# The last strip of a core's own adjacency rows: four transposed loads in place of TensorE turns

## The chip, the cores and the metric

The kernel runs on the 8 cores of one Trainium2 chip. Each core computes 512 of the 4096 output rows; no core sends anything to another. The metric is the device time of the slowest core, in microseconds (us). Of the kernel before there are three timed runs: 438.48, 438.65 and 440.14 us, with a median of 438.65 us.

## What is computed

`adj` is a 4096 x 4096 matrix in float32 and `x` is 4096 x 128. The reference is, cut to what matters:

```
h  = relu(layernorm(x))
x  = x + adj @ (exp(-evals * t)[:, None] * (adj.T @ h))      # diffusion
h  = relu(layernorm(x))
w  = where(adj < 1, exp(-(1/adj - 1)**2 / (2 * 0.5**2)), 0)
x  = x + w @ (h @ W + B)                                     # messages
```

A core needs all of `adj` by columns for `adj.T @ h`, all of it again by rows for the second product (every row's new `x` is needed for `h`), and its own 512 rows once more for the messages.

## The kernel before

**Units.** The work is a list of 272 units (`UNITS`, from `stream()`), and every engine walks this list by hand-written tables that say at which unit each helper step stands. A unit is a block of 128 partitions x 1024 values of `adj`, 512 KB. There are three kinds. A *spectrum* unit `(f, i, q)` multiplies row tile `i`, strip `q` of 1024 columns, into `adj.T @ h`; there are four segments `f` of 32 units, one a strip, and segment 3 works on the last strip (units 104 to 139 with the units in between). A *diffuse* unit `(m, g)` multiplies a transposed block of row chunk `m` into the second product; chunk 0 is the core's own 512 rows. A *message* unit uses the weights `w` for the own rows.

**A split unit on the engines.** Most units are multiplied in three parts. ScalarE (ACT) rounds the block to `hi` (line 683), VectorE (DVE) subtracts it to get the rest, `lo` (line 813), and TensorE (PE) runs six matmuls of 512 columns: two pairs with the moving `hi` (lines 903 and 904), then two with the moving `lo` (line 909). `hi` has 5 buffers and `lo` has 3, so VectorE can be at most three units ahead of TensorE. Until the segments end (unit 139, `H_END`), two of the three `lo` buffers lie in the tails of `s_hi` and `s_lo`; after it they are `more_lo`, and the first uses of the new places wait until TensorE has done with unit 139. A few units are "whole": TensorE multiplies them unsplit (line 896).

**Loads.** SyncE (SP) issues every load in the order of the units, into 10 buffers `raw` and, after the segments, 2 more, `more_raw` (line 569). Before each it waits until the buffer's earlier unit has been split (line 507) or used (line 513).

**Own rows.** The own 512 rows come in their natural layout, as row tiles 0 to 3 of the segments. `own`, 16 groups of 128 x 1024, holds them transposed; groups 4q to 4q+3 come from strip q. For each of the 16 units in `KEPT`, TensorE turns the raw block with 8 transposes of 128 x 128 into PSUM (line 924), and ScalarE (line 630; VectorE once) copies the result to `own`. In the last three segments the turn stands ahead of the unit before, and the copy 5 units after. A load into a buffer whose block is turned waits for the turn too (line 564). The own groups serve as diffuse units of chunk 0: groups 0 to 11 between the spectrum units, groups 12 to 15 as units 152 to 155, which ScalarE reads from 250.57 us on. Later they are turned in place into the weights `w`, by steps on VectorE (lines 795, 801, 807) and ScalarE (669 to 679). Until the first segment ends, groups 12 to 15 hold `h`.

**Memory.** Tensors are placed one behind the other in each partition. `node_hi` and `node_lo`, the two parts of `h`, are needed until the segments end; what is placed behind them lies over their memory:

```
    h2 = sb("h2", [P, TILES, C + 1])
    more_raw = sb("more_raw", [P, MORE_RAW, UNIT])
    more_lo = sb("more_lo", [P, LO - 1, UNIT], F32R)
    s_hi = sb("s_hi", [P, TILES - len(WHOLE_K), C], F32R)
```

`h2` takes 32 x 129 x 4 = 16,512 bytes of a partition, 128 more than a multiple of 256. All ahead of it is a multiple of 1024, so `more_raw`, `more_lo`, `s_hi`, `s_lo`, `s_whole`, `lo_slot` and `work` start 128 bytes behind a multiple of 256.

Of the kernel before, what the change touches and what calls it, by code (L numbers as in the profile page):

```python
# [8 lines left out]
F32 = mybir.dt.float32  # L9
F32R = mybir.dt.float32r  # L10
# [10 lines left out]
P = 128  # L21
N = 4096
C = 128
TILES = N // P
BLOCK = 4
ROWS = BLOCK * P
CHUNKS = N // ROWS
# [4 lines left out]
PIECES = 2  # L32
UNIT = PIECES * BANK
PARTS = BLOCK // PIECES
STRIPS = N // UNIT
GROUPS = TILES // PIECES
# [4 lines left out]
LO = 3  # L41
# [8 lines left out]
SPECTRUM, DIFFUSE, MESSAGE = "spectrum", "diffuse", "message"  # L50


def stream():


    units = []
    for f, (bank, count) in enumerate(SEGMENTS):
        for at, i in enumerate(TILE_ORDER[f]):
            units += [(SPECTRUM, f, i, q) for q in range(bank // PIECES, (bank + count) // PIECES)]
            if (f, at) in OWN_EARLY:  # L60
                units.append((DIFFUSE, 0, OWN_EARLY.index((f, at))))
    early = len(OWN_EARLY)
    units += [(DIFFUSE, 1, g) for g in range(early)]
    units += [(DIFFUSE, 0, g) for g in range(early, GROUPS)]
    units += [(DIFFUSE, 1, g) for g in range(early, GROUPS)]
    for m in range(2, CHUNKS):
        for g in range(GROUPS):
            units.append((DIFFUSE, m, g))
            if g == 9 and m in MESSAGES_IN:
                units += [(MESSAGE, MESSAGES_IN[m], q) for q in range(PARTS)]  # L70
    units += [(MESSAGE, m, q) for m in range(len(MESSAGES_IN), CHUNKS) for q in range(PARTS)]
    return units
# [19 lines left out]
UNITS = stream()  # L92
AT = {unit: u for u, unit in enumerate(UNITS)}
SEG_END = [AT[SPECTRUM, f, TILE_ORDER[f][-1], (bank + count) // PIECES - 1] for f, (bank, count) in enumerate(SEGMENTS)]
# [2 lines left out]
OWN_AT = [AT[DIFFUSE, 0, g] for g in range(GROUPS)]  # L97
LAST = CHUNKS - 1

KEPT = [u for u, unit in enumerate(UNITS) if unit[0] == SPECTRUM and unit[2] < BLOCK]  # L100
KEPT_BY_DVE = (1,)

KEEP_BANKS = ((2, 0, 6), (2,), (2,), (2,))
# [3 lines left out]
def is_own(u):  # L107
    return UNITS[u][0] == DIFFUSE and UNITS[u][1] == 0
# [35 lines left out]
MORE_RAW = 2  # L144
# [47 lines left out]
def tail_at(m):  # L192


    u = CHUNK_END[m]
    if m == LAST:
        return {step: u + 2 for step in ("copy", "add", *LN_LAGS, "centre")} | {"turn": u + 1}
    if m in (0, LAST - 1):
        return {"copy": u + 5, "turn": u + 2, "add": u + 6, "stats": u + 7, "aggr": u + 7, "ln": u + 11, "exp": u + 11,
                "nr1": u + 11, "nr2": u + 11, "rstd": u + 12, "shift": u + 12, "centre": u + 16}  # L200
    steps = {"copy": u + 5, "turn": u + 3, "add": u + 8, "centre": u + 24}
    return {step: u + 9 + lag for step, lag in LN_LAGS.items()} | steps


def keep_at(n):


    u = KEPT[n]
    first = UNITS[u][1] == 0
    steps = {"turn": u if first else u - 1, "act": None, "dve": None}  # L210
    if n in KEPT_BY_DVE:
        return steps | {"dve": u + 1}
    return steps | {"act": u + 1 if first else u + 5}
# [7 lines left out]
def weights_at():  # L221


    ended = [[("spec", f, SEG_END[f] + 4, SEG_END[f] + 14) for f in range(len(SEGMENTS))], []]
    found, start = [], 0
    for g in range(GROUPS):
        u = max(OWN_AT[g] + 4, start + WEIGHT_SPACE)
        while True:
            span = u + WEIGHT_LAGS["mask"]
            free = [k for k in range(LANES) if all(end < u or span < begin for _, _, begin, end in ended[k])]  # L230
            if free:
                break
            u += 1
        lane = free[-1]
        before = max((e for e in ended[lane] if e[3] < u), key=lambda e: e[3], default=None)
        ended[lane].append(("weights", g, u, span))
        found.append({step: u + lag for step, lag in WEIGHT_LAGS.items()} |
                     {"lane": lane, "before": before and before[:2]})
        start = u
    return found, ended  # L240
# [10 lines left out]
TAIL_AT = [tail_at(m) for m in range(CHUNKS)]  # L251
KEEP_AT = [keep_at(n) for n in range(len(KEPT))]
WEIGHT_AT, IN_LANES = weights_at()
# [8 lines left out]
def build_program():  # L262
    nc = bass.Bass("TRN2", target_bir_lowering=False, dynamic_dma_scratch_size=256)
    adj_nat = nc.dram_tensor("adj_nat", [STRIPS, TILES, P, UNIT], F32, kind="ExternalInput").ap()
    adj_t = nc.dram_tensor("adj_t", [LAST, GROUPS, P, UNIT], F32, kind="ExternalInput").ap()
    x_in = nc.dram_tensor("x_in", [CHUNKS // 2, P, 2 * BLOCK, C], F32, kind="ExternalInput").ap()
    evals = nc.dram_tensor("evals", [P, TILES], F32, kind="ExternalInput").ap()
    t_in = nc.dram_tensor("t_in", [P, 1], F32, kind="ExternalInput").ap()
# [6 lines left out]
    def sb(name, shape, dtype=F32):  # L275
        return ctx.enter_context(nc.sbuf_tensor(name, shape, dtype))

    def sem(name):
        return ctx.enter_context(nc.semaphore(name))
# [4 lines left out]
    own = sb("own", [P, GROUPS, UNIT])  # L284
# [3 lines left out]
            nc.sbuf_tensor("node_lo", [P, TILES, C], F32R) as node_lo:  # L288
        pass

    h2 = sb("h2", [P, TILES, C + 1])

    more_raw = sb("more_raw", [P, MORE_RAW, UNIT])

    more_lo = sb("more_lo", [P, LO - 1, UNIT], F32R)

    s_hi = sb("s_hi", [P, TILES - len(WHOLE_K), C], F32R)
    s_lo = sb("s_lo", [P, TILES - len(WHOLE_K), C], F32R)
# [29 lines left out]
    evals_here = sem("evals_here")  # L328
    w_here = sem("w_here")
    raw_here = [sem(f"raw_here{i}") for i in range(RAW + MORE_RAW)]  # L330
    own_turned = sem("own_turned")
    dve_kept = sem("dve_kept")
    act_kept = sem("act_kept")
# [2 lines left out]
    unit_used = sem("unit_used")  # L336
# [13 lines left out]
    h_ready = sem("h_ready")  # L350
# [54 lines left out]
    def tiles_of(tensor, half):  # L405

        count = BLOCK // HALVES
        return tensor[:, half * count:(half + 1) * count, :]
# [10 lines left out]
    def keep_bank(n):  # L419

        banks = KEEP_BANKS[UNITS[KEPT[n]][1]]
        return banks[n % len(banks)]
# [6 lines left out]
    def raw_of(u):  # L429

        slot = RAW_SLOT[NTH_LOADED[u]]
        return raw[:, slot, :] if slot < RAW else more_raw[:, slot - RAW, :]
# [19 lines left out]
    def wait_own(eng, g):  # L452

        strip = g * STRIPS // GROUPS
        last = max(n for n, u in enumerate(KEPT) if UNITS[u][3] == strip)
        by_dve = sum(n <= last for n in KEPT_BY_DVE)
        eng.wait_ge(dve_kept, by_dve)
        eng.wait_ge(act_kept, last + 1 - by_dve)
# [9 lines left out]
    def kept(n):  # L468

        _, f, i, q = UNITS[KEPT[n]]  # L470
        count = GROUPS // STRIPS
# [37 lines left out]
    def wait_split(eng, u):  # L509

        if is_whole(u):

            eng.wait_ge(unit_used, u + 1)
        else:

            wait_lo(eng, u)
# [17 lines left out]
    with ctx, nc.Block() as block:  # L534

        @block.sync
        def _(sp):
            for u in range(END):
                if u in X_LOADS:
                    c, count = X_LOADS[u]  # L540
                    at = c % 2 * BLOCK
                    sp.dma_start(x[:, c * BLOCK:(c + count) * BLOCK, :],
                                 x_in[c // 2, :, at:at + count * BLOCK, :]).then_inc(x_here[c], 16)
                if u == EVALS_AT:
                    for dst, src in ((ev_sb, evals), (t_sb, t_in)):
                        sp.dma_start(dst[:, :], src).then_inc(evals_here, 16)
                if u == W_AT:
                    for dst, src in ((w_sb, w_in), (b_sb, b_in)):
                        sp.dma_start(dst[:, :], src).then_inc(w_here, 16)
                kind = UNITS[u][0]  # L550
                if kind == MESSAGE:
                    continue
                if is_own(u):
                    continue
                n = NTH_LOADED[u]
                before = RAW_BEFORE[n]
                if before is None and n >= RAW:

                    sp.wait_ge(unit_used, H_END + 1)
                elif before is not None:  # L560
                    wait_split(sp, before)
                    if before in KEPT:

                        sp.wait_ge(own_turned, KEPT.index(before) + 1)
                if kind == SPECTRUM:
                    src = adj_nat[UNITS[u][3], UNITS[u][2]]
                else:
                    src = adj_t[UNITS[u][1] - 1, UNITS[u][2]]
                sp.dma_start(raw_of(u), src).then_inc(raw_here[RAW_SLOT[n]], 16)

            for half in range(HALVES):
                sp.wait_ge(out_added, half + 1)
                sp.dma_start(tiles_of(out, half), tiles_of(x, half)).then_inc(out_stored, 16)
            sp.wait_ge(out_stored, 16 * HALVES)
# [408 lines left out]
```

## Time and profile before

| | |
|---|---|
| median of three timed runs | 438.65 us |
| the profiled execution, its own time | 442.23 us |
| its span on the slowest core (core 0) | 440.7 us |
| spans of the other seven cores | 436.3 to 437.9 us |
| granted TensorE clock, mean of each core | 0.998 to 1.000 of 2.4 GHz |
| read from memory | 128.07 MB on a core |

The profile is of core 0 of one execution. Its own time is 1.5 us longer than its longest span, which lies outside of what the trace shows. The page gives for each engine the time it was busy, the chain of work that ended last, and groups of instructions with their mean duration and the idle time ahead of them. The trace behind it can be asked for any stretch: busy time and memory rate by stretch, instructions in order of time, and who waited for whom. Times in it count from the start of the span.

### The profile page before, as it was taken

The page shows a single profiled execution, that of the slowest core. Times are in us where ns is not written, and L with a number is a line of the kernel's source. Part 1 is how long each engine was busy: PE and PEld are TensorE (multiplying, and loading weights), DVE is VectorE, ACT ScalarE, POOL GpSimd, SP SyncE. Part 2 cuts the span into 40 slices and gives each one's busy share as a digit, 9 for nine tenths or more (in the row PEclk, how much of TensorE's full clock was granted, in tenths as well). Part 3 has the DMA queues.
Part 4 walks back from the last instruction along what each step waited for, and adds up shares of the span by engine and source line. Part 5 has one row for each costly group of instructions (what it writes and reads, how often), then busy time and mean ns, then how long its engine had stood idle before and what let it go on. Part 6 is the DMA issues. An engine that isn't in the chain of part 4 may idle for free.

```text
span 440.7 us, 7495 instructions; the slowest of 8 cores (436.3 to 440.7 us)
## 1 busy us (share of the span) xinstructions
PE 423.5 (96%) x1938; PEld 327.2 (74%) x1938; DVE 357.4 (81%) x507; ACT 352.0 (80%) x442; POOL 0.9 (0%) x9
## 2 busy tenths in 40 slices
PE   1998999999999999999999999999999999999997
PEld 1544556778888887888886788677878888787796
DVE  1634746898899998999997999999897989979921
ACT  2564766779999997989999799998797988979721
POOL 0000000000000000000000000000000000000000
PEclk9999999999999999999999999999999999999999
DMA  7999999999999999999879969999999999998000
GB/s 218 314 327 343 324 326 331 343 318 329 297 289 335 344 317 277 302 323 349 308 263 297 316 228 319 348 326 337 327 331 336 342 311 332 314 319 307 1 1 26
DMA packets 36185, 128.84 MB, mean 292 GB/s; under 512 B 4272, under 2 KB 4784, under 8 KB 36144
## 3 DMA queue, kind: packets, MB, share of 16 engines
q1 hardware_dynamic: 36144, 128.35, 88.6%
q8 instruction: 18, 0.29, 0.3%
q14 instruction: 23, 0.19, 0.2%
HBM read 128.07 MB, written 0.26 MB: 291 GB/s over the span
## 4 chain that ended last, share of the span: by engine, by line
PE 82%; DMA 10%; DVE 3%; ACT 2%; issue 2%; DVEq 0%; ACTq 0%; SPq 0%
PE ps L909 22%; PE ps L904 21%; PE ps L903 21%; DMA raw<-adj_nat 9%; PE ps L896 7%; PE ps L879 6%; PE ps L924 3%; PE ps L836 1%; DMA x<-x_in 1%; ACT hi L683 1%; ACT own L610 1%; DVE s_lo L813 1%; DVE more_lo L813 1%; DVE own L801 0%; PE ps L951 0%
## 5 line engine op out<-in xcount | busy, mean ns | idle before, releaser
L683 ACT ACTIVATE hi<-raw 128x1024 fp32r<-128x1024 f32 x194 | 199.5, 1052 | 39.6 <-DMA raw<-adj_nat 20.5
L903 PE MATMUL ps<-hi,s_hi 128*128 128x512 f32 x240 | 98.5, 411 | 0.0
L904 PE MATMUL ps<-hi,s_lo 128*128 128x512 f32 x240 | 94.1, 392 | 0.0
L903 PE MATMUL ps<-hi,node_hi 128*128 128x512 f32 x214 | 87.9, 411 | 0.7 <-ACT hi L683 0.7
L813 DVE TENSOR_TENSOR lo_slot<-raw,hi 128x1024 fp32r<-128x1024 f32 x66 | 80.5, 1219 | 7.3 <-ACT hi L683 5.8
L904 PE MATMUL ps<-hi,node_lo 128*128 128x512 f32 x214 | 84.6, 395 | 0.0
L813 DVE TENSOR_TENSOR more_lo<-raw,hi 128x1024 fp32r<-128x1024 f32 x59 | 70.9, 1216 | 13.9 <-PE ps L909 12.2
L903 PEld LDWEIGHTS ps<-hi,s_hi 128*128 128x128 f32 x240 | 45.1, 188 | 11.4 <-issue 1.7
L904 PEld LDWEIGHTS ps<-hi,s_lo 128*128 128x128 f32 x240 | 45.1, 188 | 11.2 <-issue 1.7
L903 PEld LDWEIGHTS ps<-hi,node_hi 128*128 128x128 f32 x214 | 40.2, 188 | 13.8 <-issue 5.7
L813 DVE TENSOR_TENSOR s_hi<-raw,hi 128x1024 fp32r<-128x1024 f32 x34 | 41.5, 1222 | 9.9 <-ACT hi L683 8.5
L813 DVE TENSOR_TENSOR s_lo<-raw,hi 128x1024 fp32r<-128x1024 f32 x35 | 42.8, 1222 | 6.9 <-ACT hi L683 4.8
L904 PEld LDWEIGHTS ps<-hi,node_lo 128*128 128x128 f32 x214 | 40.2, 188 | 10.2 <-issue 1.4
L909 PE MATMUL ps<-more_lo,s_hi 128*128 128x512 f32 x146 | 46.0, 396 | 1.1 <-DVE more_lo L813 1.1
L896 PE MATMUL ps<-raw,own 128*128 128x512 f32 x84 | 40.2, 615 | 1.9 <-ACT own L610 1.4
L909 PEld LDWEIGHTS ps<-more_lo,s_hi 128*128 128x128 f32 x146 | 27.2, 188 | 8.3 <-issue 2.2
L879 PEld LDWEIGHTS ps<-h,own 128*128 128x128 f32 x256 | 29.4, 191 | 0.4
L879 PE MATMUL ps<-h,own 128*128 128x129 f32 x256 | 29.5, 275 | 0.0
L896 PEld LDWEIGHTS ps<-raw,own 128*128 128x128 f32 x84 | 16.0, 196 | 17.4 <-issue 16.6
L924 PE MATMUL ps<-ident,raw 128*128 128x128 f32 x128 | 17.5, 282 | 8.1 <-DMA raw<-adj_nat 8.1
L909 PE MATMUL ps<-lo_slot,node_hi 128*128 128x512 f32 x76 | 24.0, 397 | 1.0 <-DVE lo_slot L813 0.9
L909 PE MATMUL ps<-lo_slot,s_hi 128*128 128x512 f32 x76 | 24.1, 397 | 0.4 <-DVE lo_slot L813 0.4
(75 smaller groups left out, 482.7 us busy)
## 6 DMA issues: line engine op xcount, KB each, us to landing
raw<-adj_nat SPq DMA_DIRECT2D x128, 512.0 KB, 9.8
raw<-adj_t SPq DMA_DIRECT2D x94, 512.0 KB, 8.8
more_raw<-adj_t SPq DMA_DIRECT2D x18, 512.0 KB, 8.2
x<-x_in SPq DMA_DIRECT2D x3, 512.0 KB, 15.3
x<-x_in SPq DMA_DIRECT2D x2, 256.0 KB, 5.9
out<-x SPq DMA_DIRECT2D x2, 128.0 KB, 1.7
w_sb<-w_in SPq DMA_DIRECT2D x1, 64.0 KB, 5.5
b_sb<-b_in SPq DMA_DIRECT2D x1, 64.0 KB, 7.3
```

Of the source, the lines that this page charges most:

```text
L610: last = nc.scalar.activation(dst[:, i], src[:, i], func, bias=shift[:, p, i:i + 1], scale=rstd[:, p, i:i + 1])
L683: nc.scalar.activation(hi_of(u), source(u), ACT.Copy).then_inc(hi_done, 1)
L813: nc.vector.tensor_tensor(lo_of(u), source(u), hi_of(u).bitcast(F32), ALU.subtract).then_inc(lo_done, 1)
L836: last = nc.tensor.transpose(ps[:, dst, i * P:(i + 1) * P], src(i), ident[:, :])
L879: last = nc.tensor.matmul(ps[:, SUM_BANK + half * count + i, :C + 1], source(u)[:, tile_at:tile_at + P], h2[:, BLOCK * a + PIECES * b + k, :],
L896: last = nc.tensor.matmul(ps[:, bank, :], still, source(u)[:, i * BANK:(i + 1) * BANK], start=first, stop=stop)
L903: nc.tensor.matmul(ps[:, bank, :], still_hi[:, tile, :], moving, start=first, stop=False)
L904: nc.tensor.matmul(ps[:, bank, :], still_lo[:, tile, :], moving, start=False, stop=False)
L909: last = nc.tensor.matmul(ps[:, bank, :], still_hi[:, tile, :], lo[:, i * BANK:(i + 1) * BANK], start=False, stop=stop)
L924: last = nc.tensor.transpose(ps[:, keep_bank(n) + j // BLOCK, j % BLOCK * P:(j % BLOCK + 1) * P], raw_of(v)[:, j * P:(j + 1) * P], ident[: ...
```

## The change

Segment 3's four own blocks are no longer turned. A new input `own_t`, made on the host like `adj_t`, holds groups 12 to 15 of `own` transposed, and SyncE loads them with four DMAs of 512 KB, just ahead of the loads of units 118, 128, 138 and 146. The first of them waits until the first segment is over and all of `h` has been split, since the groups hold `h` before. Users of groups 12 to 15 wait for these loads (`own_here`) instead of the copies. In memory, `h2` goes behind `more_raw` and `more_lo` and is padded to 17 x 1024 bytes, so that all tensors behind start at multiples of 1024.

```diff
+TURNED_STRIPS = STRIPS - 1
+OWN_LOADS = {118: 12, 128: 13, 138: 14, 146: 15}
-KEPT = [u for u, unit in enumerate(UNITS) if unit[0] == SPECTRUM and unit[2] < BLOCK]
+KEPT = [u for u, unit in enumerate(UNITS) if unit[0] == SPECTRUM and unit[2] < BLOCK and unit[3] < TURNED_STRIPS]
...
+    own_t = nc.dram_tensor("own_t", [GROUPS // STRIPS, P, UNIT], F32, kind="ExternalInput").ap()
...
-    h2 = sb("h2", [P, TILES, C + 1])
-
     more_raw = sb("more_raw", [P, MORE_RAW, UNIT])
-
     more_lo = sb("more_lo", [P, LO - 1, UNIT], F32R)
+
+    h2_memory = sb("h2_memory", [P, -(-TILES * (C + 1) // 256) * 256])
+    h2 = h2_memory[:, :TILES * (C + 1)].rearrange("p (t c) -> p t c", c=C + 1)
...
         strip = g * STRIPS // GROUPS
+        if strip == TURNED_STRIPS:
+
+            eng.wait_ge(own_here, 16 * (g - TURNED_STRIPS * GROUPS // STRIPS + 1))
+            return
...
+                if u in OWN_LOADS:
+                    g = OWN_LOADS[u]
+                    if g == min(OWN_LOADS.values()):
+
+                        sp.wait_ge(unit_used, SEG_END[0] + 1)
+                        sp.wait_ge(h_ready, CHUNKS)
+                    sp.dma_start(own[:, g, :], own_t[g - TURNED_STRIPS * GROUPS // STRIPS]).then_inc(own_here, 16)
```

On TensorE, at the first of the four places (ahead of unit 113 in segment 3; `node_hi` and `node_lo` are the stationary parts of `h`, `ident` the identity of a turn), there stood before:

```order
L909 MATMUL ps<-lo_slot,node_hi 128x512 x2
L924 MATMUL ps<-ident,raw 128x128 x8
L903 MATMUL ps<-hi,node_hi 128x512
L904 MATMUL ps<-hi,node_lo 128x512
L903 MATMUL ps<-hi,node_hi 128x512
L904 MATMUL ps<-hi,node_lo 128x512
L909 MATMUL ps<-s_hi,node_hi 128x512 x2
```

and now, with line numbers 15 higher:

```order
L924 MATMUL ps<-lo_slot,node_hi 128x512 x2
L918 MATMUL ps<-hi,node_hi 128x512
L919 MATMUL ps<-hi,node_lo 128x512
L918 MATMUL ps<-hi,node_hi 128x512
L919 MATMUL ps<-hi,node_lo 128x512
L924 MATMUL ps<-s_hi,node_hi 128x512 x2
```

The row of eight transposes is gone and the matmuls of two units follow each other directly; the same is so at the three later places, ahead of units 119, 125 and 131.

On SyncE, around units 108 to 151, with the semaphores that each load waits for, there stood before:

```order
L569 DMA raw<-adj_nat 128x1024 [waits lo_done] x16
L569 DMA raw<-adj_nat 128x1024 [waits lo_done,own_turned]
L569 DMA raw<-adj_nat 128x1024 [waits lo_done] x4
L569 DMA raw<-adj_nat 128x1024 [waits lo_done,own_turned]
L569 DMA raw<-adj_nat 128x1024 [waits lo_done] x4
L569 DMA raw<-adj_nat 128x1024 [waits lo_done,own_turned]
L569 DMA raw<-adj_nat 128x1024 [waits lo_done]
L569 DMA raw<-adj_t 128x1024 [waits lo_done] x3
L569 DMA raw<-adj_t 128x1024 [waits lo_done,own_turned]
L569 DMA raw<-adj_t 128x1024 [waits lo_done] x6
```

and now:

```order
L584 DMA raw<-adj_nat 128x1024 [waits lo_done] x10
L558 DMA own<-own_t 128x1024 [waits unit_used,h_ready]
L584 DMA raw<-adj_nat 128x1024 [waits lo_done] x8
L558 DMA own<-own_t 128x1024
L584 DMA raw<-adj_nat 128x1024 [waits lo_done] x8
L558 DMA own<-own_t 128x1024
L584 DMA raw<-adj_nat 128x1024 [waits lo_done] x2
L584 DMA raw<-adj_t 128x1024 [waits lo_done] x6
L558 DMA own<-own_t 128x1024
L584 DMA raw<-adj_t 128x1024 [waits lo_done] x4
```

Four loads stand in the queue that were not there, three of them with no wait of their own, and four loads no longer wait for a turn.

## Rows read from the trace of the kernel before

**Rows 1.** The page: span, and busy time of each engine.
```profile
span 440.7 us, 7495 instructions; the slowest of 8 cores (436.3 to 440.7 us)
PE 423.5 (96%) x1938; PEld 327.2 (74%) x1938; DVE 357.4 (81%) x507; ACT 352.0 (80%) x442; POOL 0.9 (0%) x9
```
**Rows 2.** The page, costliest groups: busy us, mean ns, idle before and its releaser.
```profile
L683 ACT ACTIVATE hi<-raw 128x1024 fp32r<-128x1024 f32 x194 | 199.5, 1052 | 39.6 <-DMA raw<-adj_nat 20.5
```
**Rows 3.** Waits of ScalarE from 100 to 430 us: total us, times, longest.
```profile
ACT hi L683 <- DMA raw<-adj_nat: 1.3, 1, 1.3
```
**Rows 4.** By stretch: us; busy PE, PEld, DVE, ACT, POOL; clock, DMA share, GB/s.
```profile
66.00:88.00 22.00, 21.19 (x95) 15.78 (x94) 16.95 (x15) 15.44 (x18) 0.00 (x0) 1.00 1.01 337
188.00:272.00 84.00, 83.06 (x381) 66.81 (x379) 79.44 (x85) 77.40 (x86) 0.16 (x1) 1.00 0.91 301
237.00:310.00 73.00, 71.47 (x323) 55.77 (x322) 72.07 (x98) 66.56 (x81) 0.02 (x1) 1.00 0.94 312
```
**Rows 5.** The chain that ended last, 186 to 300 us: start, us, what.
```profile
195.76 0.87 PE ps L924 x8
...
240.34 1.14 DVE lo_slot L813
241.62 0.70 PE ps L909 x2
```
**Rows 6.** TensorE in order of time around the first of the four turns.
```profile
195.14 0.62 PE L909 MATMUL ps<-lo_slot,node_hi 128*128 128x512 f32 x2
195.60 1.04 PE L924 MATMUL ps<-ident,raw 128*128 128x128 f32 x8
196.39 0.48 PE L903 MATMUL ps<-hi,node_hi 128*128 128x512 f32 x1
196.71 0.39 PE L904 MATMUL ps<-hi,node_lo 128*128 128x512 f32 x1
```
**Rows 7.** Groups by line and shape, 186 to 237 us: the turns and the copies.
```profile
L924 PE MATMUL ps<-ident,raw 128*128 128x128 f32 x32 | 4.1, 272 | 0.0
L630 ACT ACTIVATE own<-ps 128x1024 f32<-128x1024 f32 x4 | 4.0, 1009 | 0.0
```
**Rows 8.** All engines in order of time: `lo` and its use, units 118 and 137.
```profile
202.34 1.22 DVE L813 TENSOR_TENSOR lo_slot<-raw,hi 128x1024 fp32r<-128x1024 f32 x1
...
204.33 0.62 PE L909 MATMUL ps<-lo_slot,node_hi 128*128 128x512 f32 x2
...
230.89 1.22 DVE L813 TENSOR_TENSOR s_hi<-raw,hi 128x1024 fp32r<-128x1024 f32 x1
...
233.34 0.62 PE L909 MATMUL ps<-s_hi,node_hi 128*128 128x512 f32 x2
```
**Rows 9.** Waits of VectorE from 186 to 236 us.
```profile
DVE s_hi L813 <- PE ps L909: 1.8, 3, 0.9
...
DVE s_lo L813 <- PE ps L909: 0.2, 1, 0.2
```
**Rows 10.** Waits of SyncE's queue from 237 to 262 us: total, times, longest.
```profile
SPq L507 <- DVE more_lo L813: 10.9, 5, 8.2
```
**Rows 11.** SyncE in order of time: two issues next to each other.
```profile
260.86 0.86 SPq L569 DMA_DIRECT2D more_raw<-adj_t  x2
```
**Rows 12.** The one load issued at 308.26 us: KB, us to landing.
```profile
raw<-adj_t SPq DMA_DIRECT2D x1, 512.0 KB, 13.0
```
**Rows 13.** ScalarE in order of time: the first reader of that load (unit 201).
```profile
323.26 1.05 ACT L683 ACTIVATE hi<-raw 128x1024 fp32r<-128x1024 f32 x1
```
**Rows 14.** The page: loads into the two kinds of buffers, median us to landing.
```profile
raw<-adj_t SPq DMA_DIRECT2D x94, 512.0 KB, 8.8
more_raw<-adj_t SPq DMA_DIRECT2D x18, 512.0 KB, 8.2
```
**Rows 15.** The page: weight loads from the two kinds of places.
```profile
L903 PEld LDWEIGHTS ps<-hi,s_hi 128*128 128x128 f32 x240 | 45.1, 188 | 11.4 <-issue 1.7
...
L903 PEld LDWEIGHTS ps<-hi,node_hi 128*128 128x128 f32 x214 | 40.2, 188 | 13.8 <-issue 5.7
```

More of the change, by code:

```diff
@@ L330, in build_program @@
     raw_here = [sem(f"raw_here{i}") for i in range(RAW + MORE_RAW)]
+    own_here = sem("own_here")
     own_turned = sem("own_turned")
@@ L972 @@
             .reshape(LAST, GROUPS, P, UNIT)
+        own_turned = a[:ROWS].reshape(ROWS, GROUPS, PIECES, P).transpose(1, 3, 2, 0).reshape(GROUPS, P, UNIT)
         in_maps.append({
+            "own_t": np.ascontiguousarray(own_turned[TURNED_STRIPS * GROUPS // STRIPS:]),
             "adj_nat": np.ascontiguousarray(nat),
```

## The prediction

> **What bounds the kernel now.** I read the page first, for the busy shares: TensorE is busy 423.5 of 440.7 us, VectorE 357.4 and ScalarE 352.0 [rows 1]. Shares are means over stages, so the next question is which wait ends last in the stage that the change touches, segment 3, which runs from about 186 to 237 us. ScalarE is the first reader of most loads, and its idle time says whether memory holds the kernel up: it waits 20.5 us for loads in all [rows 2], but only 1.3 us of that after 100 us [rows 3]. So the start is bound by memory and the rest is not. In the chain of waits, from 186 to 300 us, TensorE's own instructions follow one another, the turns among them; only a few VectorE steps break in, as the `lo` subtraction at 240.34 just after the segments [rows 5]. Segment 3 is bound by TensorE's order of instructions, then, and what is taken out of that order comes off the end, as long as VectorE, ScalarE and the loads can follow. From 237 to 310 us VectorE is busy 72.07 of 73 us [rows 4]: there it sets the pace, and that stretch begins when TensorE has done with unit 139.
>
> **TensorE loses four turns.** One turn, from rows: the last pair of matmuls starts at 195.14, the turn at 195.60, so a matmul takes 0.23 us. The first matmul behind the turn starts at 196.39, the second at 196.71. Without the turn, the second would start at 195.60 + 0.23 = 195.83 [rows 6]. The turn costs 196.71 - 195.83 = 0.88 us; the chain has 0.87 for it [rows 5]. There are 32 transposes in segment 3, four turns of eight [rows 7], so TensorE's order gets 4 x 0.88 = 3.5 us shorter. This is the upper end of this term.
>
> **ScalarE loses four copies** of 1009 ns, 4.0 us [rows 7]. In 188 to 272 us it is busy 77.40 of 84 us [rows 4], idle for 6.6. A pace 3.5 us faster would halve that; with the copies gone its idle time stays as it was. I count nothing for this by itself, since TensorE did not wait for ScalarE there: what the copies give pays for the faster pace.
>
> **VectorE loses nothing,** and is the next to be late. It computes `lo` ahead of TensorE, and the lead is smallest at units 118 and 137 [rows 8]. Between VectorE's end and TensorE's start 0.14 us pass when TensorE waits (240.34 + 1.14 = 241.48, then 241.62 [rows 5]). At unit 118 `lo` is done at 202.34 + 1.22 = 203.56 and used at 204.33. One turn lies ahead, so TensorE would want it at 203.45; it gets it at 203.70, a loss of 0.25. VectorE has no pause before that with which to move up. Behind it, VectorE has pauses, waits for TensorE of 1.8 + 0.2 = 2.0 us [rows 9], which shrink as TensorE comes earlier; so VectorE moves up by at most 2.0 us in segment 3. At unit 137 `lo` is done at 230.89 + 1.22 = 232.11 and used at 233.34. All four turns lie ahead: TensorE wants it at 233.34 - 3.52 + 0.25 = 230.07, VectorE is done at 232.11 - 2.0 = 230.11 at the earliest, plus 0.14 is 230.25: another 0.18. Sum for TensorE and VectorE together: 3.52 - 0.25 - 0.18 = **3.1 us**. If VectorE did not move up at all, unit 137 alone would bound it: 233.34 - 232.11 - 0.14 = 1.1 us of gain. That is the lower end. I take 3.1, as VectorE's pauses are all waits for the engine that becomes faster.
>
> **After the segments** VectorE's first step into `more_lo` waits for unit 139, so its paced stretch of 73 us starts 3.1 us earlier and keeps its length; the two short stalls of TensorE there, as the one at 241.62 [rows 5], stay as they are. Nothing is won or lost behind it.
>
> **Four loads more.** Each is 512 KB. In the stretch where ScalarE waits for loads, a core gets 337 GB/s with the DMA engines' share at 1.01 [rows 4], so a load costs 524,288 bytes / 337 GB/s = 1.56 us of them, four cost 6.2 us. From 188 to 272 us, where they must fit, the core moves 301 GB/s at a share of 0.91 [rows 4]: (337 - 301) x 84 us = 3.0 MB are free. The four loads take 2.1 MB, and 3.1 us less time takes 3.1 x 337 GB/s = 1.0 MB. So they fit, with nothing over. SyncE shows that this stretch ends in a real pause: it waits 8.2 us in one piece for `more_lo` before it may issue the next load [rows 10], and a backlog can drain in that time. I take no cost on the path. The bounds are 0 and, if nothing at all were free, the price below. Of SyncE's queue: two issues next to each other take 0.86 us [rows 11], so each new load holds up the next by 0.43 us, against landing times of 8 us [rows 14]; the wait of the first new load is for the first segment's end, long past, and four waits for a turn go. I count nothing for these. The groups are first used by unit 152, and the last new load goes out ahead of that of unit 146, which itself is issued several buffers ahead of its use; so no reader waits for it.
>
> The Trainium skill, SBUF — State Buffer, section "A bandwidth-pool intuition that's wrong (but worth ruling out)", says that HBM is almost always the end-to-end bottleneck, not SBUF. That rule speaks against this change, which gives memory traffic for TensorE time; by its figure of about 358 GB/s per core four loads would cost an estimated 5.9 us. The trace agrees before 100 us, where ScalarE waits for loads, and not behind it [rows 2, 3].
>
> **Memory places.** Engine speed on places 128 bytes off: weight loads from `s_hi` (off) and `node_hi` (on) both take 188 ns [rows 15]. Loads into `more_raw` (off) land after 8.2 us, into `raw` (on) after 8.8 [rows 14]. So I count nothing. Bounds from these rows: even a gain as large as the 0.6 us between the two landing times lies in leads, not on the path; a loss has no row that hints at it.
>
> The Trainium skill, DMA: Bandwidth & Descriptors, section "How a descriptor splits into AXI transactions", has it that a descriptor that starts off a multiple of 256 bytes needs an extra transaction. By that the 18 loads to `more_raw` would have been slower; the trace has them a little faster.
>
> **Sum.** The profiled execution took 442.23 us, a span of 440.7 on core 0; by this sum it would take 442.23 - 3.1 = 439.1. The other cores run the same order and end up to 4.4 us earlier [rows 1]. The median of the three runs lies 3.6 us below the profiled execution, so the forecast is 438.65 - 3.1 = **435.5 us**, 0.7% less. About 0.5%, 2.2 us, is what a measurement of this kernel can tell from no change.
>
> **Rivals.**
> *VectorE does not follow.* If VectorE's order can't move up (its pauses turn out to be held by ScalarE, or the copies' time is not used), the gain is 1.1 us: 437.5 us. For it: VectorE is busy 79.44 of 84 us [rows 4]. Against it: its waits name TensorE [rows 9].
> *Memory becomes the bound (the slower one).* Suppose 301 GB/s from 188 to 272 us is what the eight cores together get there, and not what SyncE asks for. Then all later loads come 6.2 us later, and no faster TensorE moves them up. The place where it would tell is around 320 us: the load issued at 308.26 lands after 13.0 us [rows 12], at 321.3, and is read at 323.26 [rows 13], a lead of 2.0 us. It decides from a backlog of 2.0 us on. At the full 6.2 the kernel would be 4.2 us slower: 442.9 us. With half of it, 3.1, the loads would be 1.1 us late for the old pace: 439.8. For it: the sum of free bytes above comes out at nothing left, and all cores add their loads at about the same time. The Trainium skill's rule on HBM, named above, would have it this way. Against it: SyncE's 8.2 us pause, and ScalarE's mere 1.3 us of waits behind 100 us [rows 3].
> *The whole of TensorE's share, or the layout counts after all.* TensorE gets its 3.5 us, 435.1, or a little more if loads into `more_raw` speed up. It is hardly to be told from the forecast.
>
> **How the numbers follow.** Forecast with its third rival (434.5 to 436.4): 0.63. VectorE does not follow, or loads take a part back (436.5 to 440.8): 0.25. Memory bound, at the half or the full price and over 440.8: 0.12. The first is faster by more than 0.5%, the second within, the third slower. The range runs from 434.4, TensorE's full 3.5 us and 0.7 for the spread of the runs, to 439.8, the slow rival at half its price; what it leaves out is that rival's full price and a few chances in a hundred below.
>
> **What would show it.** Right: 96 transposes at the turn's line instead of 128, and none in segment 3; unit 139 and all behind it some 3 us earlier on each core, against the start of the span; waits of VectorE for TensorE in segment 3 mostly gone; TensorE waiting a few tenths for `lo` there; ScalarE still not waiting for loads after 100 us; 130.2 MB read. Wrong: ScalarE idle for loads between 200 and 330 us, a longer stall just after the segments, or TensorE waiting several times for `lo` in segment 3, with most of the 3.5 us back in those waits.

## The result, and the profile after

The changed kernel takes 434.31 us (median of four runs, 434.06 to 434.55), against 438.64 us for the kernel before beside it (four runs, 438.48 to 440.14). That is 4.3 us less, where 3.1 were forecast, and just below the range's lower end of 434.4. The quotient of the two medians is 0.990; the ratio on record is 0.9877, with a 95% interval of 0.9861 to 0.9894, and a second chip below has 0.9895. Either way the kernel is faster by more than was forecast. Lines of the kernel after are 15 higher in the part that matters.

The page of the profile after, of core 7: span and TensorE, where the chain that ended last lies, and how long loads take to land.

```profile
span 433.0 us, 7409 instructions; the slowest of 8 cores (430.1 to 433.0 us)
PE 415.5 (96%) x1906; PEld 323.5 (75%) x1906; DVE 357.0 (82%) x507; ACT 349.3 (81%) x438; POOL 0.9 (0%) x9
...
HBM read 130.17 MB, written 0.26 MB: 301 GB/s over the span
...
PE ps L924 20%; PE ps L918 18%; PE ps L919 18%; DMA raw<-adj_nat 9%; PE ps L911 7%; PE ps L894 7%; DMA raw<-adj_t 3%; PE ps L939 2%; ACT hi L698 2%; DMA x<-x_in 1%; PE ps L851 1%; DVE more_lo L828 1%; DVE s_lo L828 1%; ACT own L625 1%; DVE lo_slot L828 1%
...
raw<-adj_t SPq DMA_DIRECT2D x94, 512.0 KB, 10.3
more_raw<-adj_t SPq DMA_DIRECT2D x18, 512.0 KB, 10.4
own<-own_t SPq DMA_DIRECT2D x4, 512.0 KB, 11.5
```

TensorE is 8.0 us less busy than before [rows 1], though the turns that went account for only four times 1.04 us of row time [rows 6]. Loads into `raw` and `more_raw` land 1.5 and 2.2 us later [rows 14]; that alone says little, as e1 below, without the new loads, has 10.0 and 10.4 us too. A transfer, `raw<-adj_t`, now stands in the chain with 3%.

**Where the time went, by stretch.** Spans of single executions don't serve for this. The first `lo` matmul of unit 47 comes at 91.7 to 97.6 us, by core and execution, since the stretch before it waits for memory; from there on the cores of one kernel agree to 0.1 us wherever nothing waits for loads. So the table counts from one unit's first `lo` matmul to another's in the time-ordered rows of TensorE, as a mean over the eight cores of the profiled execution, in us. The columns e1 to a2 are experiments below.

| units | before | after | e1 layout | e2 loads | a1, 64 columns | a2 later |
|---|---|---|---|---|---|---|
| 47 to 112 | 97.58 | 96.15 | 96.22 | 97.57 | 96.11 | 96.13 |
| 112 to 139 (the turns) | 40.97 | 37.85 | 40.36 | 37.84 | 37.84 | 37.85 |
| 139 to 149 | 16.52 | 17.23 | 16.41 | 16.76 | 16.42 | 16.43 |
| 149 to 165 | 23.21 | 23.83 | 23.31 | 23.53 | 23.29 | 23.28 |
| 165 to 193 | 41.76 | 41.49 | 41.48 | 41.77 | 41.48 | 41.48 |
| 193 to 263 | 102.80 | 101.36 | 101.36 | 102.80 | 101.36 | 101.36 |

Before to after, the turns' stretch gives 3.1 us, three stretches without one of the four turns give 1.43 + 0.27 + 1.44 = 3.1 us, and from 139 to 165 0.71 + 0.62 = 1.3 us are lost, on the worst core 2.9. Each of the three has its own rows.

**The turns.** The turn's line after, then the waits of TensorE and the busy times from 190 to 228 us, all on core 7.

```profile
L939 PE MATMUL ps<-ident,raw x96: 270/273/446, 8.3 to 165.4; 128*128 128x128 f32 x96
```
```profile
PE ps L924 <- DVE lo_slot L828: 0.4, 1, 0.4
```
```profile
190.00:228.00 38.00, 37.58 (x164) 30.18 (x163) 37.60 (x35) 35.33 (x37) 0.00 (x0) 1.00 1.00 336
```

There are 96 transposes instead of 128, the last at 165.4 us. VectorE is now busy for 37.60 of 38 us, its waits for TensorE of 2.0 us there [rows 9] are gone, and TensorE waits once for `lo`, 0.4 us: VectorE now has no time to spare.

**The matmuls' spacing.** TensorE in order of time in the stretch from 193 to 263, before (core 0) and after (core 7): from the two matmuls on `lo_slot` to the next two, six matmuls, with no wait.

```profile
342.80 0.63 PE L909 MATMUL ps<-lo_slot,s_hi 128*128 128x512 f32 x2
343.26 0.39 PE L903 MATMUL ps<-hi,s_hi 128*128 128x512 f32 x1
...
344.19 0.63 PE L909 MATMUL ps<-more_lo,s_hi 128*128 128x512 f32 x2
```
```profile
336.20 0.62 PE L924 MATMUL ps<-lo_slot,s_hi 128*128 128x512 f32 x2
336.66 0.39 PE L918 MATMUL ps<-hi,s_hi 128*128 128x512 f32 x1
...
337.56 0.62 PE L924 MATMUL ps<-more_lo,s_hi 128*128 128x512 f32 x2
```

Six matmuls, one unit, took 344.19 - 342.80 = 1.39 us before and take 337.56 - 336.20 = 1.36 us after: 232 and 227 ns each, at the full granted clock (1.00) in both. The names, shapes and order are the same; only addresses differ.

**The loss.** ScalarE's waits from 205 to 246 us on core 7, and the busy times from 188 to 272 us.

```profile
ACT hi L698 <- DMA raw<-adj_t: 3.5, 6, 1.0
ACT hi L698 <- DMA raw<-adj_nat: 1.2, 1, 1.2
```
```profile
188.00:272.00 84.00, 81.22 (x351) 63.17 (x349) 80.61 (x88) 76.74 (x87) 0.16 (x1) 1.00 0.99 327
```

Then the same place in order of time on core 7: two steps of ScalarE, two of VectorE, and TensorE's first `lo` matmul of units 142 and 149.

```profile
237.80 1.06 ACT L698 ACTIVATE hi<-raw 128x1024 fp32r<-128x1024 f32 x1 [0.98 <-DMA raw<-adj_t]
239.91 1.06 ACT L698 ACTIVATE hi<-raw 128x1024 fp32r<-128x1024 f32 x1 [1.05 <-DMA raw<-adj_t]
```
```profile
239.03 1.23 DVE L828 TENSOR_TENSOR more_lo<-raw,hi 128x1024 fp32r<-128x1024 f32 x1 [0.75 <-ACT hi L698]
241.14 1.23 DVE L828 TENSOR_TENSOR more_lo<-raw,hi 128x1024 fp32r<-128x1024 f32 x1 [0.88 <-ACT hi L698]
```
```profile
233.82 0.47 PE L924 MATMUL ps<-lo_slot,s_hi 128*128 128x512 f32 x1 [0.42 <-DVE lo_slot L828]
245.98 0.47 PE L924 MATMUL ps<-lo_slot,s_hi 128*128 128x512 f32 x1 [1.09 <-DVE lo_slot L828]
```

Read upward, TensorE waits 1.09 us for `lo`, VectorE had waited 0.75 and 0.88 us for ScalarE, and ScalarE 0.98 and 1.05 us for loads. From unit 142 to 149 pass 245.98 - 233.82 = 12.2 us, where the kernel before takes 11.0 on every core. By core it is now 10.9 to 13.2 us. The memory rate from 188 to 272 us rose from 301 to 327 GB/s, at a share of 0.99 instead of 0.91 [rows 4]: nothing is left over.

### The profile page after: what moved, and what is told of

The parts are those of the page before. It is cut to its first block, busy times and chain, and to the rows that moved or that the text cites. A ratio compares the mean times of both kernels' runs of the same rounds, so it can differ in the third digit from the quotient of the medians.

```text
span 433.0 us, 7409 instructions; the slowest of 8 cores (430.1 to 433.0 us)
## 1 busy us (share of the span) xinstructions
PE 415.5 (96%) x1906; PEld 323.5 (75%) x1906; DVE 357.0 (82%) x507; ACT 349.3 (81%) x438; POOL 0.9 (0%) x9
## 4 chain that ended last, share of the span: by engine, by line
PE 74%; DMA 13%; DVE 5%; ACT 4%; issue 3%; DVEq 0%; ACTq 0%; SPq 0%
PE ps L924 20%; PE ps L918 18%; PE ps L919 18%; DMA raw<-adj_nat 9%; PE ps L911 7%; PE ps L894 7%; DMA raw<-adj_t 3%; PE ps L939 2%; ACT hi L698 2%; DMA x<-x_in 1%; PE ps L851 1%; DVE more_lo L828 1%; DVE s_lo L828 1%; ACT own L625 1%; DVE lo_slot L828 1%
## 5 line engine op out<-in xcount | busy, mean ns | idle before, releaser
L919 PE MATMUL ps<-hi,node_lo 128*128 128x512 f32 x214 | 83.5, 390 | 0.0
L894 PEld LDWEIGHTS ps<-h_memory,own 128*128 128x128 f32 x256 | 29.4, 191 | 0.4
L894 PE MATMUL ps<-h_memory,own 128*128 128x129 f32 x256 | 29.5, 275 | 0.0
L911 PEld LDWEIGHTS ps<-raw,own 128*128 128x128 f32 x84 | 16.1, 196 | 16.4 <-issue 15.6
L924 PE MATMUL ps<-s_lo,node_hi 128*128 128x512 f32 x70 | 21.8, 392 | 0.9 <-DVE s_lo L828 0.9
## 6 DMA issues: line engine op xcount, KB each, us to landing
more_raw<-adj_t SPq DMA_DIRECT2D x18, 512.0 KB, 10.4
```

The lines of the kernel that those rows point to most:

```text
L894: last = nc.tensor.matmul(ps[:, SUM_BANK + half * count + i, :C + 1], source(u)[:, tile_at:tile_at + P], h2[:, BLOCK * a + PIECES * b + k, :],
L911: last = nc.tensor.matmul(ps[:, bank, :], still, source(u)[:, i * BANK:(i + 1) * BANK], start=first, stop=stop)
L919: nc.tensor.matmul(ps[:, bank, :], still_lo[:, tile, :], moving, start=False, stop=False)
L924: last = nc.tensor.matmul(ps[:, bank, :], still_hi[:, tile, :], lo[:, i * BANK:(i + 1) * BANK], start=False, stop=stop)
```

## The experiments

The theory after this reading: the turns' 3.1 us came as forecast; the new addresses shorten the split matmuls and give about as much again; the four loads' bytes make later loads late and take 1 to 2 us back. The rivals: the addresses do nothing and the shorter spacing comes with the missing turns or the loads; and the loss at units 139 to 165 is VectorE, which cannot follow a TensorE that is 3 us earlier. Where several runs stand together they ran on one chip.

### Each half of the change alone

e1 has the change of memory alone, e2 the loads alone (the changed kernel with the memory of before):

```diff
 e1, against the kernel before
-    h2 = sb("h2", [P, TILES, C + 1])
     more_raw = sb("more_raw", [P, MORE_RAW, UNIT])
     more_lo = sb("more_lo", [P, LO - 1, UNIT], F32R)
+    h2_memory = sb("h2_memory", [P, -(-TILES * (C + 1) // 256) * 256])
+    h2 = h2_memory[:, :TILES * (C + 1)].rearrange("p (t c) -> p t c", c=C + 1)
 e2, against the changed kernel: the same lines the other way
```

> Only the memory layout of the change (h2 behind, padded to 17 x 1024 bytes); the four turns stay and no load is added. Theory L (the places of the tensors set the matmul interval): interval of split matmuls 227 ns as after the change, not 232 as before; unit 193 to unit 263 in 101.3 us, not 102.8; unit 112 to unit 139 in 40.5 us (turns still there); whole time 433.5 to 435.5 us. Rival T (the interval has to do with the turns or the instruction stream): 232 ns, 102.8 us, whole time 438.6 +- 0.8 us.

> Only the loads in place of the turns; the memory layout of before. Theory L: interval 232 ns; unit 112 to unit 139 some 3.1 us shorter than before (41.0 to 37.9); the loads come behind TensorE at units 139 to 151 by less than after the change, as the pace is slower, so a stall of 0 to 1 us there; whole time 435.5 to 437 us. Rival T: interval 227 ns, whole time 434.3 us as after the change.

On a chip where the kernel before takes 440.3 us (median of 17 runs), e1 takes 437.33 (6 runs; ratio 0.9929, interval 0.9908 to 0.9950) and e2 438.21 (12 runs; 0.9955, 0.9936 to 0.9974). So **the layout alone gives 3.1 us, and turns and loads together 2.0 us.** The two sum to 1.16%, where the whole change has 1.23%, within the intervals (a second chip, below, has 1.05%). As gains, 3.1 to 5.1 us were expected of e1 and 1.6 to 3.1 of e2, so e1 came out at the low end; both absolute times lie above what was expected, on a chip where the kernel before takes 1.7 us more than in the first measurement.

The table says where. In e1 the six matmuls of a unit take 1360 ns and the three stretches without one of the four turns are as in the changed kernel; with the turns still there, the turns' stretch gives 0.6 us. In e2 the six take 1390 ns, those stretches are as before, and the turns' stretch is 37.8 us, the same as in the changed kernel though its matmuls are slower. VectorE's `lo` steps from unit 112 to 139 take 37.6 us in e2 (core 0) and in a1 (core 1) alike: with the turns gone, a shorter spacing brings nothing more there. So the halves don't simply add. By the table e1 gains 3.7 us and e2 2.6, and the whole change 4.9, as e1's 0.6 us in the turns' stretch is not there a second time and the loads cost more at the faster pace. From 139 to 165 e2 loses 0.6 us to loads, with waits of ScalarE for loads of 2.4 to 4.8 us on a core from 188 to 272 us. e1, without the loads, has no such wait on any core.

### Order or address

e3 leaves `h2` in its place and only pads it; e4 puts it behind `more_raw` and `more_lo` without padding, so that these two alone start at round addresses:

```diff
 e3, against the kernel before
-    h2 = sb("h2", [P, TILES, C + 1])
+    h2_memory = sb("h2_memory", [P, -(-TILES * (C + 1) // 256) * 256])
+    h2 = h2_memory[:, :TILES * (C + 1)].rearrange("p (t c) -> p t c", c=C + 1)
 e4, against the kernel before
-    h2 = sb("h2", [P, TILES, C + 1])
     more_raw = sb("more_raw", [P, MORE_RAW, UNIT])
     more_lo = sb("more_lo", [P, LO - 1, UNIT], F32R)
+    h2 = sb("h2", [P, TILES, C + 1])
```

> The kernel before, with h2 left in its place but padded to 17 x 1024 bytes, so that all behind it starts at multiples of 1024. If round addresses are what counts: interval 227 ns, like the layout of the change. If the order of the tensors counts: 232 ns.

> The kernel before, with h2 moved behind more_raw and more_lo but not padded: more_raw and more_lo at multiples of 1024, s_hi, s_lo, s_whole, lo_slot and work 128 bytes off. If the places of s_hi to work count: 232 ns in the segments and in the chunks. If more_raw and more_lo count: 227 ns in the chunks, 232 in the segments. If only the order counts: 227 ns.

One run each, beside e1's: e3 437.32 us, with 1360 ns for a unit's six matmuls, as e1; e4 439.84 us, with 1387 to 1400 ns, as before. The order of the tensors does nothing: e3 has the whole gain without a change of order. Round places for `more_raw` and `more_lo` alone bring nothing either, so the gain needs the tensors behind `h2`. Whether the place of `more_lo` counts once those are round, e4 does not show; f2 below, which moves another `lo` buffer, speaks for it.

### Which tensor, and how round

On e1, four kernels move some of the tensors off again: `s_hi`, `s_lo` and `s_whole` by 128 bytes (f1), `lo_slot` alone (f2), `work` alone (f3), and everything from `s_hi` on by 256 bytes, which is off 1024 but a multiple of 256 (f4):

```diff
 f1 (f2 and f3: the same two lines around lo_slot, around work)
+    sb("gap", [P, 32])
     s_hi = sb("s_hi", [P, TILES - len(WHOLE_K), C], F32R)
     s_lo = sb("s_lo", [P, TILES - len(WHOLE_K), C], F32R)
     s_whole = sb("s_whole", [P, len(WHOLE_K), C])
+    sb("fill", [P, 224])
 f4
+    sb("gap", [P, 64])
     s_hi = sb("s_hi", [P, TILES - len(WHOLE_K), C], F32R)
```

> The layout of the change with the turns of before, but s_hi, s_lo and s_whole 128 bytes off a multiple of 256; lo_slot, work and all behind them round. If the stationary parts' places set the matmul interval: 232 ns in the chunks (stationary s_hi, s_lo), and 227 in the segments where node_hi and node_lo are stationary, save where s_hi and s_lo hold lo. If what VectorE and ScalarE write elsewhere sets it: 227 ns in the chunks.

> As above, but lo_slot alone 128 bytes off. If the place of the moving lo sets the interval: the matmuls that read lo_slot (a third of the lo pairs) at 232 ns or more, all others at 227. If any tensor off its place slows the whole kernel: all at 232.

> As above, but work alone 128 bytes off (TensorE reads it only in the turns of the sums). If the writes of ScalarE and VectorE to a place off slow TensorE: 228 to 232 ns while weights are worked on; otherwise 227 ns all through.

> As above, but everything from s_hi on 256 bytes off a multiple of 1024. If a multiple of 256 is enough: 227 ns as in the layout of the change. If it takes 512 or 1024: 232 ns as before.

One run each, on another chip than e1, so their times stand beside each other only; one run of the kernel before took 444.73 us there. From the starts of successive matmuls, over all cores and all units with no wait inside, medians in ns for the six matmuls of a unit with `s_hi` and `s_lo`:

| | f1 | f2 | f3 | f4 | before | e1 |
|---|---|---|---|---|---|---|
| time, us | 441.87 | 439.31 | 438.50 | 437.46 | | |
| from `lo` in `lo_slot` on | 1397 | 1380 | 1360 | 1360 | 1390 | 1360 |
| from `lo` in `more_lo` on, next in `lo_slot` | 1396 | 1360 | 1360 | 1360 | 1390 | 1360 |
| units 193 to 263, us | 103.0 | 101.7 | 101.4 | 101.4 | 102.8 | 101.4 |

**A matmul operand that starts 128 bytes off a multiple of 256 slows TensorE; one that is off 1024 by 256 does not.** f2 is the cleanest case, since it moves one moving operand of one unit in three. TensorE in f2, core 2, in order of time:

```profile
335.83 0.62 PE L911 MATMUL ps<-lo_slot,s_hi 128*128 128x512 f32 x2
336.29 0.39 PE L905 MATMUL ps<-hi,s_hi 128*128 128x512 f32 x1
...
337.21 0.62 PE L911 MATMUL ps<-more_lo,s_hi 128*128 128x512 f32 x2
...
338.57 0.39 PE L911 MATMUL ps<-more_lo,s_hi 128*128 128x512 f32 x1
```

From `lo_slot` on, the six take 337.21 - 335.83 = 1.38 us, from `more_lo` on 338.57 - 337.21 = 1.36 us. Over all cores and such units the medians of the six steps from one start to the next, from the first matmul on `lo_slot` on, are 234, 224, 232, 232, 231 and 227 ns. So two matmuls with the moved operand cost 20 ns together, and part of it shows behind them, on matmuls whose own operands lie round. In f1 the stationary operands are off, and a unit that uses them takes 36 ns more; a weight load from there still takes 188 to 189 ns, so the cost shows in the spacing and not in the weight load's own row. In the segments, where the stationary `node_hi` and `node_lo` lie round in every kernel, `lo` in the tails of `s_hi` and `s_lo` makes it 1380 to 1383 ns in f1, and `lo` in `lo_slot` 1380 in f2: a moving operand is enough. The costs do not add up: with all of these off, as before, a unit takes 1390 ns, less than with the stationary ones alone. `work`, which no split matmul reads, costs nothing (f3). What in the chip does this, no run shows.

### The price of the loads

On the changed kernel: a1 keeps the four loads in their places but gives each 64 of its 1024 columns. a2 sends them, whole, behind the load of unit 151, with a semaphore each; a3 spreads them ahead of units 146, 148, 150 and 152.

```diff
 a1
-                    sp.dma_start(own[:, g, :], own_t[g - TURNED_STRIPS * GROUPS // STRIPS]).then_inc(own_here, 16)
+                    sp.dma_start(own[:, g, :64], own_t[g - TURNED_STRIPS * GROUPS // STRIPS][:, :64]).then_inc(own_here, 16)
 a2
-OWN_LOADS = {118: 12, 128: 13, 138: 14, 146: 15}
+OWN_LOADS = {152: 12, 153: 13, 154: 14, 155: 15}
-    own_here = sem("own_here")
+    own_here = [sem(f"own_here{i}") for i in range(GROUPS // STRIPS)]
 a3
-OWN_LOADS = {118: 12, 128: 13, 138: 14, 146: 15}
+OWN_LOADS = {146: 12, 148: 13, 150: 14, 152: 15}
```

> The changed kernel itself, as the measure for the three beside it. Both theories: a ratio to the kernel before of 0.986 to 0.990; unit 142's to unit 149's lo matmuls take 10.9 us on some cores and 12 to 13.3 on others, with ScalarE waiting for loads there; matmuls of a pair 227 ns apart.

> Each of the four new loads brings 64 of its 1024 columns, so 15/16 of the four groups' data is left out; the program's order and all else stay. Memory theory (the loads' 2.1 MB make the loads behind them late, and ScalarE and TensorE wait for those at units 139 to 151): ScalarE's waits there are gone, units 142 to 149 take 10.9 us on every core, and the time is 1 to 2 us below the changed kernel's on the same chip, a ratio to the kernel before of 0.983 to 0.986. Rival (the stall there is VectorE, which cannot follow a TensorE that is 3 us earlier): the stall stays, and the time is within 0.4 us of the changed kernel's.

> The four loads go out behind the load of unit 151 and ahead of those of 152 to 155, all bytes moved, with a semaphore each. Memory theory: ScalarE no longer waits at units 139 to 151 (142 to 149 back to 10.9 us on every core); the same bytes then press on the loads of units 156 and later, where ScalarE reads at a slower pace, so a part of it may come back there: 0.5 to 1.5 us below the changed kernel's time. Rival (VectorE cannot follow): 142 to 149 as in the changed kernel, time within 0.4 us of it. If TensorE has to wait for the new groups themselves, whose first reader is unit 152's segment, it is slower than the changed kernel by 1 us or more.

> The four loads go out ahead of those of units 146, 148, 150 and 152, one by one. Memory theory: in between, 0 to 1 us below the changed kernel's time, with what is left of ScalarE's waits at units 148 to 156. Rival (VectorE): within 0.4 us of the changed kernel.

On one chip, where the kernel before takes 440.25 us (11 runs):

| | median, us | runs | ratio to before | 95% interval |
|---|---|---|---|---|
| the changed kernel | 435.94 | 6 | 0.9895 | 0.987 to 0.992 |
| a1, 64 columns | 433.83 | 5 | 0.9864 | 0.9843 to 0.9884 |
| a2, behind unit 151 | 433.78 | 5 | 0.9859 | 0.9842 to 0.9877 |
| a3, at 146 to 152 | 433.82 | 4 | 0.9857 | 0.984 to 0.9874 |

All three are 2.1 to 2.2 us below the changed kernel, though the intervals still overlap a little with its own. The stretches tell it without doubt: from 142 to 149 the three take 10.9 us on every core, where the changed kernel beside them takes up to 13.2. TensorE in a1 (core 1) at units 142 and 149, and ScalarE's longest waits there from 188 to 272 us:

```profile
234.38 0.47 PE L924 MATMUL ps<-lo_slot,s_hi 128*128 128x512 f32 x1 [0.40 <-DVE lo_slot L828]
...
245.30 0.39 PE L924 MATMUL ps<-lo_slot,s_hi 128*128 128x512 f32 x1
```
```profile
ACT hi L698 <- PE ps L924: 2.7, 7, 0.9
ACT s_hi L667 <- DVE work L777: 1.0, 1, 1.0
```

In a1 no wait for a load is left on any core, and 245.30 - 234.38 = 10.9 us. a2 still has such waits, 0.2 to 2.3 us on four cores, and a3 1.2 to 4.2 us on all eight; by the stretches none of them reached TensorE. VectorE's order is the same as in the changed kernel, so the rival falls: VectorE can follow, and it was the data that came late. In a2 (core 2), SyncE in order of time, and the busy times from 188 to 272 us:

```profile
229.57 0.97 SPq L584 DMA_DIRECT2D more_raw<-adj_t  x2
230.70 2.61 SPq L558 DMA_DIRECT2D own<-own_t  x4
233.41 11.57 SPq L584 DMA_DIRECT2D raw<-adj_t  x10
```
```profile
188.00:272.00 84.00, 82.53 (x359) 64.79 (x358) 82.28 (x93) 78.44 (x88) 0.16 (x1) 1.00 1.00 329
```

a2 moves every byte, at a share of 1.00, and loses nothing that a1 keeps: the bytes as such cost nothing, the place of the four loads in the queue did. In the changed kernel, on core 7, units 147 to 151 are read 0.1 to 0.3 us after they land and units 156 to 160 after 3.4 to 5.6 us: slack lies directly behind the place that starves. In a2, on core 2, the first are read 2.7 to 4.3 us after landing and the second 2.2 to 3.3.

The kernel before shows it too. On core 0, the load of unit 151, issued at 237.23 us, and that of unit 156, issued at 238.14, each with its time to landing and its first reader:

```profile
more_raw<-adj_t SPq DMA_DIRECT2D x1, 512.0 KB, 7.0
248.60 1.04 ACT L683 ACTIVATE hi<-more_raw 128x1024 fp32r<-128x1024 f32 x1
```
```profile
raw<-adj_t SPq DMA_DIRECT2D x1, 512.0 KB, 8.0
256.82 1.04 ACT L683 ACTIVATE hi<-raw 128x1024 fp32r<-128x1024 f32 x1
```

Unit 151 is read 4.3 us after its load lands and unit 156 10.7 us after; over all cores it is 2.9 to 7.2 us for units 147 to 151 and 8.5 to 11.1 for 156 to 160. A delay of the 6.2 us that the prediction has for four loads uses up most of the first and none of the second.

Of the gains over the changed kernel, a1's was expected at 1 to 2 us and came out at 2.1; a2's was expected at 0.5 to 1.5 us and came out at 2.2; a3's at 0 to 1 and came out at 2.1. So a2 or a3 is the version to keep, at 0.986 of the kernel before.

## Why the prediction missed, step by step

- **TensorE and VectorE, 3.1 us: right.** From unit 112 to 139 the time falls from 41.0 to 37.8 us, by 3.1, and by as much in e2, where the matmuls keep their spacing. Most of the reasoning held too: VectorE's 2.0 us of pauses are used up, VectorE is busy 37.60 of 38 us, and TensorE waits for `lo` a few tenths. In e2 the loss at unit 118 is there as forecast, a step of 481 ns where 232 is usual, 0.25 us. The second, 0.18 us at unit 137, is not: `lo` is ready 0.45 us ahead of its use there.
- **"Memory places. ... So I count nothing": wrong, the step that failed.** The layout alone gives 3.1 us (e1). The term it put at nothing is the spacing of the split matmuls. The prediction compared weight loads, 188 ns from both kinds of places [rows 15], and landing times [rows 14]; it did not ask about the interval between split matmuls, which goes from 232 to 227 ns. Rows 6 held 0.23 us, which is too coarse to tell the two apart, and a TensorE that is busy nearly all the time multiplies 5 ns by some 1,360 matmuls. The trace of before could not show a gain, since in each of its split units at least one operand lay off, but "nothing" had been taken from two proxies, neither of which is the quantity that TensorE's order consists of. The bound "lies in leads, not on the path" was for the wrong operation.
- **"I take no cost on the path" for four loads: wrong, and it hid the size of the first miss.** The stretches from 139 to 165 lose 1.4 us in the mean of the cores against a1, and 0.8 in the second profiled execution of the changed kernel; the worst core loses 2.9 in both. The median time, which goes by the slowest core, loses 2.1 us. The sum was right that the loads fit "with nothing over", and drew the wrong end from it: SyncE's pause of 8.2 us [rows 10], from about 252 to 260 us, comes after ScalarE has read unit 151 in the kernel before; in the changed one the backlog reaches ScalarE ahead of that. A mean over 84 us says nothing of where in it a buffer runs dry.
- **"Nothing is won or lost behind it": right up to unit 165 but for that loss, wrong behind it.** Without the loss VectorE's paced stretch keeps its length, as said: from 139 to 149 it is 16.5 us before and 16.4 in a1 and a2. From 165 to 263 TensorE's new spacing wins 0.27 + 1.44 = 1.7 us.
- **The rivals.** "VectorE does not follow" did not occur. "Memory becomes the bound" was right in kind and wrong in place and price: it came at units 138 to 151, between 221 and 245 us on core 7, and not at 320 us, and at 1 to 2 us of the 6.2. "The layout counts after all" was right that it counts, but had the loads into `more_raw` as its mechanism and put it at "a little more" than 3.5 us; with only `more_raw` and `more_lo` on round places, e4 took 439.84 us against 440.3.

So the result of -4.3 us comes from three terms: about -3.1 for the turns, -3.1 for the addresses and +1 to +2 for the loads. That it lies as near to the forecast of -3.1 as it does is luck: two terms that the forecast had at zero have opposite signs. The forecast range ended too high because the term counted as nothing was as large as the whole.

The Trainium skill, SBUF — State Buffer, section "A bandwidth-pool intuition that's wrong (but worth ruling out)", has HBM as the end-to-end bottleneck almost always. The runs here agree in part: the loss lies where memory runs at a share of 0.99, but the price was 2.1 us, not the 5.9 estimated from the page's figure, and there was none that could be measured for loads sent behind unit 151, at a share of 1.00.

## What to carry to other kernels

Where an engine bounds a kernel, price a change of addresses by the interval between that engine's own instructions, and make a test of it: padding one tensor by 896 bytes, so that those behind it start at round places, was worth 0.7% here (e3, one run; e1, six), as much as the change that it came with. When transfers are added, look not only for free bytes over a stretch: compare the time that they take with the leads, from landing to first read, of the loads queued right behind them, and put them where those leads are longer. The smallest lead of the whole run does not tell the place: in the kernel before, units 183 and 184 have 1.1 to 2.0 us on cores 0 and 3, less than units 147 to 151, and it was the latter, close behind the new loads, that starved. And when two edits come in one change, run each alone: a gain near the forecast can be the sum of two terms that the forecast had at zero.

## What the hardware showed that was not expected

- TensorE's spacing of 128 x 512 matmuls in float32r, as a mean over a unit's six, was 227 ns with all operands at multiples of 1024 bytes or some of them 256 behind one (f4), and 230 to 233 ns with some 128 bytes behind one, at the same granted clock. No other offsets were run. The cost isn't confined to the matmul with the moved operand (f2: 234, 224, 232, 232, 231, then 227). The Trainium skill, SBUF — State Buffer, section "Operand start alignment", asks that an operand start at a multiple of its element size and calls that a rule of legality, not of speed; the addresses here are all legal by it, and the difference in time is measured beside it.
- By 30 ns on each of some 227 split units the spacing would be worth 6.8 us, and only 3.1 came out (3.7 by e1's stretches from unit 47 to 263): from 139 to 193, where VectorE sets the pace (busy 72.07 of 73 us from 237 to 310 [rows 4]), e1 gains just 0.3 us, and the first `lo` matmul of unit 47 varies between 91.7 and 97.6 us by core and execution, which hides the 26 split units ahead of it.
- Which cores starve differs between executions of the same kernel: from 142 to 149, cores 1, 3 and 7 take 12.2 to 13.2 us in one and cores 5 and 6 13.2 and 12.7 in another, with cores at 10.9 us beside them in both.
